# The search for the capacity thresholds of a routed MLP: octal digits, seven candidates each, ten rounds in place of fifteen

**Profile.** One profiled execution on the slowest core, in us unless ns is written; L12 is line 12 of the kernel. 1 busy time (PEld: TensorE's weight loads), 2 busy tenths in 40 slices (PEclk: granted clock), 3 DMA queues, 4 the chain that ended last, 5 costly groups with the idle time before them and its releaser, 6 DMA issues. The chain is left out here.

```text
span 3529.0 us, 93217 instructions
## 1 busy us (share of the span) xinstructions
PE 3225.2 (91%) x38300; PEld 2804.0 (79%) x38300; DVE 2408.0 (68%) x5201; ACT 1322.5 (37%) x2912; POOL 1651.1 (47%) x1800
## 2 busy tenths in 40 slices
PE   8479999999757999999999999999995699999998
PEld 8349999999734777777777777777774399999998
DVE  6756666665338777788788887787756566666664
ACT  2023333333222545445454454444440133333333
POOL 2215555554256555555555555554212055555552
PEclk9999999999867999999999999999996599999999
DMA  6612333332100000000000000000001023332321
GB/s 204 174 36 56 67 67 70 71 70 46 28 11 9 17 16 20 16 20 20 16 20 16 20 20 16 19 13 13 14 17 45 22 64 67 67 67 67 67 55 25
DMA packets 122629, 154.41 MB, mean 44 GB/s; under 512 B 27872, under 2 KB 108384, under 8 KB 122080
## 3 DMA queue, kind: packets, MB, share of 16 engines
q1 hardware_dynamic: 82608, 97.03, 8.9%
q0 software_dynamic: 30720, 42.62, 7.6%
q10 hardware_dynamic: 8880, 8.79, 0.7%
HBM read 101.34 MB, written 55.45 MB: 44 GB/s over the span
## 5 line engine op out<-in xcount | busy, mean ns | idle before, releaser
L678 DVE TENSOR_TENSOR act_low<-th,act 128x512 fp32r<-128x512 f32 x320 | 392.7, 1227 | 223.6 <-ACT act L655 223.6
L655 ACT ACTIVATE act<-th 128x512 fp32r<-128x512 f32 x320 | 202.4, 632 | 631.8 <-DVE th L675 631.8
L578 PE MATMUL bank<-dT,wg 128*128 128x256 f32 x1280 | 368.7, 288 | 3.0 <-DVE dT_low L662 3.0
L578 PE MATMUL bank<-wd,act 128*128 128x256 f32 x1280 | 360.6, 282 | 2.0 <-DVE act_low L678 1.8
L578 PE MATMUL bank<-dT,wu_low 128*128 128x256 f32 x1280 | 361.5, 282 | 0.0
L578 PE MATMUL bank<-dT_low,wg 128*128 128x256 f32 x1280 | 361.2, 282 | 0.0
L578 PE MATMUL bank<-dT_low,wu 128*128 128x256 f32 x1280 | 361.1, 282 | 0.0
L578 PE MATMUL bank<-dT,wg_low 128*128 128x256 f32 x1280 | 360.7, 282 | 0.0
L578 PE MATMUL bank<-dT,wu 128*128 128x256 f32 x1280 | 360.7, 282 | 0.0
L578 PE MATMUL bank<-wd_low,act 128*128 128x256 f32 x1280 | 360.4, 282 | 0.0
L578 PE MATMUL bank<-wd,act_low 128*128 128x256 f32 x1280 | 359.5, 281 | 0.0
(11 more groups left out here) (269 smaller groups left out, 8546.4 us busy)
## 6 DMA issues: line engine op xcount, KB each, us to landing
stage<-in_wg SPq DMA_DIRECT2D x16, 1024.0 KB, 5.0
stage<-in_wu SPq DMA_DIRECT2D x16, 1024.0 KB, 5.0
stage<-in_wd SPq DMA_DIRECT2D x16, 1024.0 KB, 5.5
x<-in_x SPq DMA_DIRECT2D x16, 512.0 KB, 5.5
tmp_xn<-xn ACTq DMA_DIRECT2D x16, 512.0 KB, 6.0
x<-tmp_x SPq DMA_DIRECT2D x64, 128.0 KB, 2.1
out<-x SPq DMA_DIRECT2D x64, 128.0 KB, 2.1
tmp_xn<-xn SPq DMA_DIRECT2D x64, 128.0 KB, 2.3
```

The costliest lines, as they stand in the source:

```text
L578: m = nc.tensor.matmul(out, left[x].bitcast(F32R), right[y].bitcast(F32R), start=first and n == 0, stop=last and n == 2)
L655: nc.scalar.activation(act_[par][0][:, 2 * r:2 * r + 2, :].rearrange("p f w -> p (f w)").bitcast(F32R), th[q][:, :], ACT.Copy).then_inc(ac ...
L678: v.tensor_tensor(rest.bitcast(F32R), th[q][:, :], lead, ALU.subtract).then_inc(act_ready, 1)
```

**Timings so far.**

| what | before |
|---|---|
| median of 3 runs | 3527.11 us (3525.89 to 3529.85) |
| the profiled execution, time / span | 3530.84 us / 3529.0 us |
| TensorE busy | 3225.2 us, 91% |
| VectorE busy | 2408.0 us, 68% |
| GpSimd busy | 1651.1 us, 47% |
| ScalarE busy | 1322.5 us, 37% |
| granted TensorE clock, the whole execution | 0.959 |
| granted clock, slices 31 to 34 of 40 (88 us each), in tenths | 9, 6, 5, 9 |
| granted clock, slices 1 to 4 of 40, in tenths | 9, 9, 9, 9 |

**Computes.**

```python
N = xf.shape[0]                                   # 8192
capacity = max(1, int(CF * N / E))                # 1280
logits = xf @ router_w.T
probs = jax.nn.softmax(logits, axis=-1)
topw, topi = jax.lax.top_k(probs, K)              # K = 2 of E = 8
topw = topw / (topw.sum(-1, keepdims=True) + 1e-06)
...
order = jnp.lexsort((-fw, fe))                    # by expert, largest weight first
...
rank = jnp.arange(N * K) - starts[se]
keep = rank < capacity
...
x = x + 0.5 * _L0_ffn_ref(_layernorm(x, axis=-1), ...)
x = x + _L0_attn_ref(_layernorm(x, axis=-1), ...)
x = x + 0.5 * _L0_ffn_ref(_layernorm(x, axis=-1), ...)
```

**Change tried.** Each round tries the seven candidates of one octal digit instead of the three of a digit of base four. Ten rounds cover the 30 bits instead of fifteen. Every tile that had room for three candidates has room for seven, and TensorE's sums fill 448 columns of the bank instead of 192.

```diff
@@ -359,11 +359,12 @@
         place = sb("place", [P, TOPK, TILES], I32)
         w = self.bank[:, 7, :].rearrange("p (e t) -> p e t", e=E)
         per = lambda n, d=F32: sb(n, [P, E], d)
+        WAYS = 7
         least, count, quota = per("least", I32), per("count"), per("quota")
-        cand, counts = sb("cand", [P, 3, E], I32), sb("counts", [P, 3, E])
-        hit = [sb(f"hit{k}", [P, E, TILES], BF16) for k in range(3)]
-        digit, found = (self.bank[:, 6, 32 * k:32 * k + 3 * E].rearrange("p (k e) -> p k e", k=3) for k in range(2))
-        digit, chosen = digit.bitcast(I32), self.bank[:, 6, 64:64 + E].bitcast(I32)
+        cand, counts = sb("cand", [P, WAYS, E], I32), sb("counts", [P, WAYS, E])
+        hit = [sb(f"hit{k}", [P, E, TILES], BF16) for k in range(WAYS)]
+        digit, found = (self.bank[:, 6, P * k:P * k + WAYS * E].rearrange("p (k e) -> p k e", k=WAYS) for k in range(2))
+        digit, chosen = digit.bitcast(I32), self.bank[:, 6, 2 * P:2 * P + E].bitcast(I32)
         flat = lambda t: t[:, :, :].rearrange("p e t -> p (e t)")
         te = lambda t: t[:, :, :].rearrange("p e t -> p t e")
         over_t = lambda t: t.unsqueeze(2).to_broadcast([P, E, TILES])
@@ -372,7 +373,7 @@
         A = lambda t: t[:, :, :]
         tt, ts = v.tensor_tensor, v.tensor_scalar
         done = self.own_dve.done
-        ROUNDS, GROUP = 15, 8
+        ROUNDS, GROUP = 10, 8
         counted, summed, masked, ranked, rated, turned, kept_w = (
             self.sem("ch_" + n) for n in ("counted", "summed", "masked", "ranked", "rated", "w_turned", "w_kept"))
 
@@ -387,12 +388,12 @@
 
         def pe():
             for r in range(ROUNDS):
-                for k in range(3):
-                    nc.tensor.wait_ge(counted, turn * (3 * ROUNDS + 1) + 3 * r + k + 1)
+                for k in range(WAYS):
+                    nc.tensor.wait_ge(counted, turn * (WAYS * ROUNDS + 1) + WAYS * r + k + 1)
                     for t in range(0, TILES, GROUP):
                         m = nc.tensor.matmul(bank[0][:, k * E * GROUP:(k + 1) * E * GROUP], self.ones_b[:, :], hit[k][:, :, t:t + GROUP], start=t == 0, stop=t == TILES - GROUP)
                 m.then_inc(summed, 1)
-            nc.tensor.wait_ge(counted, (turn + 1) * (3 * ROUNDS + 1))
+            nc.tensor.wait_ge(counted, (turn + 1) * (WAYS * ROUNDS + 1))
             nc.tensor.wait_ge(masked, 2 * turn + 1)
             nc.tensor.matmul(bank[0][:, 0:E], c("ones"), count[:, :], start=True, stop=True).then_inc(summed, 1)
             for k, mask in enumerate((above, equal)):
@@ -405,19 +406,19 @@
             for _ in self.rate(turn, 1, rows, cols, A(p), A(a), small):
                 pass
             v.tensor_copy(A(w), A(self.dense))
-            for k in range(3):
-                v.memset(digit[:, k, :], (k + 1) << 2 * (ROUNDS - 1))
+            for k in range(WAYS):
+                v.memset(digit[:, k, :], (k + 1) << 3 * (ROUNDS - 1))
             v.memset(least[:, :], 0).then_inc(rated, 1)
             v.wait_ge(rated, turn + 1)
             for r in range(ROUNDS):
-                done(tt(cand[:, :, :], digit, least[:, :].unsqueeze(1).to_broadcast([P, 3, E]), ALU.bitwise_or))
-                for k in range(3):
+                done(tt(cand[:, :, :], digit, least[:, :].unsqueeze(1).to_broadcast([P, WAYS, E]), ALU.bitwise_or))
+                for k in range(WAYS):
                     tt(A(hit[k]), A(w), over_t(cand[:, k, :].bitcast(F32)), ALU.is_ge).then_inc(counted, 1)
-                ts(digit, digit, 2, None, ALU.logical_shift_right)
+                ts(digit, digit, 3, None, ALU.logical_shift_right)
                 v.wait_ge(summed, sums + r + 1)
-                done(v.tensor_reduce(counts[:, :, :].rearrange("p k e -> p (k e)"), bank[0][:, 0:3 * E * GROUP].rearrange("p (x t) -> p x t", t=GROUP), AX.X, ALU.add))
-                done(ts(found, counts[:, :, :], float(CAP), float(1 << 2 * (ROUNDS - 1 - r)), ALU.is_ge, ALU.mult))
-                with nc.allow_low_precision(reason="sums of up to three times one power of two are exact"):
+                done(v.tensor_reduce(counts[:, :, :].rearrange("p k e -> p (k e)"), bank[0][:, 0:WAYS * E * GROUP].rearrange("p (x t) -> p x t", t=GROUP), AX.X, ALU.add))
+                done(ts(found, counts[:, :, :], float(CAP), float(1 << 3 * (ROUNDS - 1 - r)), ALU.is_ge, ALU.mult))
+                with nc.allow_low_precision(reason="sums of up to seven times one power of two are exact"):
                     done(v.tensor_reduce(chosen, found.rearrange("p k e -> p e k"), AX.X, ALU.add))
                 done(tt(least[:, :], chosen, least[:, :], ALU.bitwise_or))
             floor = over_t(least[:, :].bitcast(F32))
```

**Predicted.** VectorE alone was taken to set the pace in both turns' rounds. Five rests saved (10.1 us) against 25 compares added (15.1) and 3.6 for wider steps gave 8.6 us a turn; with memsets 3545 us, range 3539 to 3550.

**After the run.** About level: a run takes 0.40% more time than it did.

The changed kernel takes 3540.88 us (median of 7 runs, 3538.52 to 3543.36) against 3527.11 us for the kernel before (7 runs, 3524.51 to 3529.85). The ratio is 1.0040 with a 95% interval of 1.0028 to 1.0051, so the change makes the kernel slower by 10 to 18 us. The execution that was profiled took 3539.18 us, with a span of 3537.4 us.

The account below looks back on a forecast made before the run.

Parts of the forecast that it names:

- The sum: Both turns: a round of 6.62 us, 66.2 us a turn instead of 57.7, plus memsets, giving 3545 us.
- three compares of 0.605 us: VectorE in each round: three compares take 1.89 us where one takes 0.68, so a further one costs 0.605 us.
- a rest of 2.02 us: Each round outside the compares: the wait for TensorE's last sums and the small steps, about 2.02 us.
- the wider steps: Each round: reduction growing from 192 to 448 elements adds 0.26 us, three small steps from 24 to 56 add 0.1.
- the 1.0 ns for an element of the reduction: Reduction in each round: 192 elements take 0.36 us and 24 take 0.19, so about 1.0 ns an element.
- the sums keep pace with the compares: TensorE in the rounds: one candidate's sums keep pace with one compare; VectorE's wait at round end stays 0.6 to 0.7 us.
- Landing in full on the end: Rounds of both turns: nothing else fills the stretch, so what it gains or loses lands in full on the end.
- About half a microsecond for eight more memsets: Memsets of both turns: eight more add about half a microsecond to the kernel.
- The rounds' part of the sum: Rounds of both turns: 8.6 us more a turn, 17 us for both.
- The clock as a way to the other side: Experts after second turn: TensorE's better granted clock wins back some 25 us, ending at 3520 us; given little, faster 0.04.

**Why the prediction was right.**

**The sum.** The prediction was 3545 us with a range of 3539 to 3550; 3540.88 us was measured, slower by 13.8 us (10 to 18) where about 18 were forecast. The main cause of the slowdown is the number of compares: seven candidates in ten rounds are 70 compares of all weights a turn instead of 45 (the search runs twice, and each time is a turn), each takes VectorE 0.60 us, one after the other, and the ten rounds take 66.0 us where fifteen took 57.7. Both turns show this, so 16.7 us come from the rounds. The measured median lies 1.9 us above the lower edge of the range; the mechanism was right, and the centre was about 4 us too high.

**Fixed part and part per candidate.** The prediction split a round into three compares of 0.605 us and a rest of 2.02 us, and let the rest grow by 0.36 us for the wider steps. It forecast 6.62 us a round; the trace shows 6.60. One reading behind it was not clean: the 1.0 ns for an element of the reduction came from a reduction of 192 elements and a `TENSOR_SCALAR` step of 24, two different operations. It came out right all the same: reductions of 64, 192 and 448 elements take 0.22, 0.36 and 0.62 us. With one candidate a round, in thirty rounds, a round took 2.47 us, so one line (1.78 us + 0.689 us for each candidate) goes through one, three and seven candidates. By it the change saves five fixed parts a turn, 8.9 us, and adds 25 candidates, 17.2 us, which is 8.3 us more. A binary digit costs 2.47 us a bit, one of base four 1.92 us and an octal one 2.20 us. With thirty rounds of one the kernel took 3559.5 us. Base four is the cheapest of the three.

**What the saving is worth.** Ten rounds of three candidates, with the last five rounds left out, shortened each turn by 19.0 us net of an added step. Against this kernel the seven candidates put 27.5 us back (6.60 instead of 3.85 us in ten rounds): 24.2 us for 40 compares, the rest for the reduction and the small steps. Less the 19.2 us of the five rounds (the 19.0 and the 0.2 of the added step) that is the measured 8.3 us a turn.

**TensorE.** The prediction held that the sums keep pace with the compares. They do: 56 matmuls took 4.20 us beside compares of 4.28, and VectorE waited 0.57 us for the last of them where it had waited 0.61. Ten rounds took 66.0 us in the second turn too, where the granted clock was 0.50 instead of 1.00.

**"Landing in full on the end."** The prediction took the rounds' added time as the kernel's. For a lengthening this holds within the noise. In the traces the list of each expert's tokens, which the experts wait for, comes 8.3 us later in the first turn (239.9 instead of 231.6 us), all of what the rounds there were lengthened by. With octal digits in the second turn alone the kernel took 6.05 us more (3 to 10) than before, and with them in the first turn as well 7.0 us more again. It would have been wrong for a saving: of the 38 us that five rounds less took out of the two turns 7.2 came back in the first. There VectorE's steps on SBUF came to lie beside GpSimd's splitting of the weights and waited for its instructions to end (one step of 0.69 us took 2.90). In the kernel before, those steps begin 0.2 us after the splitting ends.

**Mis-sized terms.** "About half a microsecond for eight more memsets" was too much: the four more of a turn are there in 0.06 us (0.16 us for seven against 0.10 for three), 0.1 us in all. The rounds' part of the sum was put at 17.2 us and is 16.7. That leaves 2 to 4 us between the 16.7 us of the traces and the 13.0 and 13.8 us of the medians.

**The clock as a way to the other side.** The prediction gave a small chance to this: TensorE, busier in the rounds, gets a better granted clock in the experts after the second turn, where the page was read to show 0.6 and 0.5. It had the place wrong. In the row of 40 slices on the page of the kernel before, the 6 and the 5 are slices 31 and 32 (2647 to 2823 us), not 32 and 33 as the table of the kernel before has it:

```profile
PEclk9999999999867999999999999999996599999999
```

They cover the second turn itself, whose list is ready at 2806.9 us, and little was left behind it to win. In the windows of the kernel before, and then of the changed one, TensorE's busy time is the number behind the window's length, and the granted clock is the last number but two:

```profile
2700.00:2800.00 100.00, 56.12 (x403) 33.27 (x404) 75.48 (x161) 10.91 (x8) 12.78 (x4) 0.50 0.04 11
2800.00:2900.00 100.00, 90.28 (x710) 86.41 (x708) 54.84 (x67) 30.43 (x59) 48.30 (x29) 0.90 0.28 71
```

```profile
2700.00:2800.00 100.00, 60.07 (x538) 38.37 (x538) 81.57 (x154) 8.19 (x6) 12.80 (x4) 0.50 0.04 11
2800.00:2900.00 100.00, 90.27 (x664) 82.53 (x663) 55.70 (x67) 29.54 (x53) 44.98 (x26) 0.85 0.27 70
```

TensorE was busy for 60.1 us of the 100 instead of 56.1, and the granted clock stayed at 0.50, its lower level (1.2 GHz). It rises after the experts' matmuls have begun (these at 2815.9 us, 1.00 from 2820 us on; in the changed kernel at 2823.7 us, 1.00 from 2830 us on), and from 2900 us on both traces show 1.00. From the second turn's list to the end it is 722.7 us (2814.7 to 3537.4) against 722.1 (2806.9 to 3529.0). Nothing was won back there.

**What stays open.** The work between the turns differs between profiled executions, also of one kernel: the changed one showed 2508.7 and 2513.3 us in two profiles, the kernel with the first turn as before 2513.1, and the one with thirty rounds 2512.5. The 2517.6 us of the one profile of the kernel before are the longest of these, from an execution that was itself 3.7 us above its median. Chance is thus enough for the difference between the two traces. But all three kernels with longer rounds stand 1.6 to 3.7 us below the sum of their rounds in the medians (31.1 for 32.7, 6.05 for 8.3, 13.0 and 13.8 for 16.7), and each single deficit is within its interval. The kernel with five rounds less stands below its sum too (32.7 us saved, where 38.0 less the 7.2 make 30.8), so this does not go with the lengthening alone. Whether two or three microseconds are gained systematically, and where, was not settled.

**What to carry to other kernels.**

Where a search runs in rounds on one engine, its cost is rounds x (fixed part + candidates x cost of one candidate). With a fixed part f and c for a candidate, a digit of b bits costs (f + (2^b - 1) c) / b a bit; here f = 1.78 and c = 0.689 us, and of the one, two and three bits that were measured two win. Fewer rounds pay only while the fixed part is large beside the candidates that are added, and both can be read from one round of a timeline. Before shortening such a stretch, look at what another engine does beside it: here 7.2 us of a saving of 19.0 us in the first turn were lost to GpSimd's work.

**What the runs showed of the hardware that was not expected.**

Four VectorE steps that read only SBUF (two inputs, or a conversion of 64 elements from float to integer) waited until a GpSimd instruction on SBUF was over: 0.20 us became 1.46 and 3.32 us, 0.69 became 1.36 and 2.90. Steps that read PSUM beside the same GpSimd instructions kept their 0.69 and 1.22 us, and a reduction, which reads one input from SBUF, kept 1.02 us. The compares of the search, which read the weights from PSUM, kept 678 to 692 ns in both turns, with the splitting beside some of them; no run moved the weights to SBUF to show that this is the reason. It went the other way too: a VectorE step with two SBUF inputs that began at 170.31 us together with GpSimd's subtraction kept its 0.69 us, and the subtraction took 5.05 us (another one, begun while such a step was still going, 4.82), where in the first turn of the kernel before it took 4.49 or 4.50.

TensorE's lower clock cost the rounds nothing: in the first turn the granted clock was 1.00 and in the second 0.50, and the rounds took 57.7 us in both (66.0 us in both with seven candidates).
